# Decoder layer, first group of steps: head 0 split on ScalarE and VectorE, x transposed by token halves, zero matmuls ahead, weight preparation and three loads moved to later steps

## The chip, the cores and the metric

The kernel runs on one core of a Trainium2 chip. The metric is the time of one execution in microseconds (us) on the device. Before the change the median of 3 runs is 598.96 us (598.8 to 600.06).

## The reference

Sixteen sequences of 128 tokens, 256 features each, go through one decoder layer. All is float32.

```python
x = x + attn(_layernorm(x), w_qkv, w_o)               # 16 heads of 128
x = x + xattn(ctx, ctx, _layernorm(x), ssm_kernel, D) # head_dim 8, causal convolution of k*v, gated by q
x = x + ffn(_layernorm(x), weight, bias)              # one 256x256 linear layer with binarised weights

# attn, per sequence and head:
q, k, v = split(x @ w_qkv)
probs   = softmax(q @ k.T / sqrt(128))
out     = concat(probs @ v over heads) @ w_o
# as the reference writes it, the value step is einsum('bhqk,bhkd->bhkd', probs, v):
# v[k, d] is multiplied by the sum over q of probs[q, k]
```

## The kernel before

**Tiling.** The 16 sequences are taken in 4 groups of 4 sequences (512 tokens). Within a group the kernel runs 16 steps, one attention head a step. The first group is written out on its own ("first"), groups 1 and 2 are a loop ("middle"), then comes "last", and "after" is the tail. The steps of a group also carry the cross attention and the linear layer of the group before.

**Precision.** A float32 product is made of three products of a coarser type: each operand is split in a high part (a Copy on ScalarE) and a low part (value minus high part, on VectorE or GpSimd). `three` (L831) issues the three matmuls, so a projection of one head (q, k or v) is 6 matmuls of 128x512.

**TensorE, one step t** (L1006 to L1033): q(t), k(t), then `output_product(t-3)`, `scores(t-1)`, `column_sums(t-2)`, v(t), with short pieces through `bank_x` between them ("ctx", "conv", "lin_w") as the table `USES` says. The product of head t-2 is thus the third piece of step t+1, behind q(t+1) and k(t+1). It waits for `vals_lo` of its head.

**ScalarE, one step t** (L540 to L561): save q(t), `probs_high(t-2)`, save k(t), pieces of `bank_x`, `exps(t-1)`, `vals_high(t-2)`, save v(t), and in the first group at even t `prep_high(t//2+2)`, then the last piece of `bank_x`.

**VectorE, one step t** (L728 to L780): `vals_low(t-3)`, row inverse and `divide(t-2)`, `probs_low(t-2)`, `row_max(t-1)`, `weigh(t-2)`, and in the first group at odd t `prep_low(t//2+2)`.

**Weights.** `prep_high(p)` and `prep_low(p)` split the v weights and the output weights of the pair of heads 2p and 2p+1: two Copies of 128x512 on ScalarE, two subtractions of 128x512 on VectorE, each subtraction behind its Copy. Pairs 0 and 1 are split before the first step, pair p (2 to 7) at step 2p-4 on ScalarE and at step 2p-3 on VectorE. The q and k weights of head h are split by GpSimd (`split_head`, L356), two operations a head. From head 2 on it waits until k(h-1) is done, and it writes the buffer of head h-2.

**Queues.** All DMAs go through SyncE's queue in program order: x of group 0, raw weights of heads 0 and 1, pairs 0 and 1, context, the small tensors, bias, x again as the residual (`x2`); then for each head its raw weights, the store of split weights of head h-2, and every second head a pair's load.

**Start.** LayerNorm moments and normalisation of x in two token halves on VectorE (the power -1/2 is GpSimd's), transposes on TensorE (`transpose_next_x`, L914), `xT_high` on ScalarE, `xT_low` on VectorE, then q(0).

Of the kernel before, what the change touches and what calls it, by code (L numbers as in the profile page):

```python
# [23 lines left out]
F32 = mybir.dt.float32  # L24
FR = mybir.dt.float32r
ALU = mybir.AluOpType
ACT = mybir.ActivationFunctionType
# [3 lines left out]
def decoder_layer(nc, x, ctx_in, w_qkv, w_o, ssm, skip, w_lin, bias, out):  # L31
    P = 128
# [57 lines left out]
    with ctx:  # L90
# [161 lines left out]
        def _(sp):  # L252
            def load_raw(h):

                after(sp, w_ready, h - 1)
                for m in range(2):
                    sp.dma_start(w_raw[:, h % 2, m], w_dram[m, :, :, h * HD:(h + 1) * HD]).then_inc(w_loaded[h % 2], 16)
# [19 lines left out]
            def load_prep(p):  # L277

                after(sp, prep_ready, 2 * (p - 1))
                loaded = prep_loaded[p % 2]  # L280
                sp.dma_start(wv_sb[:, p % 2], w_dram[2, :, :, 2 * p * HD:(2 * p + 2) * HD]).then_inc(loaded, 16)
                sp.dma_start(wo_sb[:, p % 2], wo_dram[:, 2 * p:2 * p + 2, :]).then_inc(loaded, 16)
# [8 lines left out]
            def toeplitz_part(n):  # L291

                if n == 0:
                    sp.wait_ge(pad_ready, 1)
                    sp.dma_start(pad_dram[:, :], pad_sb[0:CH, :]).then_inc(pad_stored, 16)
                elif n == 1:
                    sp.wait_ge(pad_stored, 16)
                    sp.dma_start(rows_dram[:, :, :].rearrange("l h m -> h l m"),
                                 bass.AP(pad_dram, P, [[3 * P, CH], [-1, P], [1, 2 * P]])).then_inc(rows_stored, 16)
                else:  # L300
                    sp.wait_ge(rows_stored, 16)
                    sp.dma_start(toeplitz[:, :, :], rows_dram[:, :, :]).then_inc(toeplitz_loaded, 16)

            def group(kind, g, last):
                for h in range(2, HEADS):
                    if kind == "first":
                        load_raw(h)
                        keep_head(h - 2)
                    else:
                        load_split(g, h)  # L310
                    if kind == "first" and h % 2 == 1 and h // 2 + 1 < PAIRS:
                        load_prep(h // 2 + 1)
                    if kind == "first" and h in (4, 6, 8):
                        toeplitz_part(h // 2 - 2)
                    if h == 5 and not last:
                        sp.wait_ge(xT_ready, 2 * g + 2)
                        load_x(g + 1)
                    if h == 10 and not last:
                        sp.wait_ge(x_written, bank_turn(kind, g, ("ctx", 1)))
                        sp.dma_start(ctx_sb[:, :, :], ctx_dram[g + 1]).then_inc(ctx_loaded, 16)  # L320
                if kind == "first":
                    keep_head(HEADS - 2)
                    keep_head(HEADS - 1)
                    for stored in w_stored:
                        sp.wait_ge(stored, 16 * HEADS)
                if not last:
                    load_split(g + 1, 0)
                    load_split(g + 1, 1)
                if kind != "first":
                    sp.wait_ge(y_biased, 2 * g)  # L330
                    sp.wait_ge(ln_ready[2], 2 * g)
                    sp.dma_start(x2[:, :, :], x_dram[g]).then_inc(x2_loaded, 16)
                    store_y(kind, g)

            load_x(0)
            load_raw(0)
            load_raw(1)
            load_prep(0)
            load_prep(1)
            sp.dma_start(ctx_sb[:, :, :], ctx_dram[0]).then_inc(ctx_loaded, 16)  # L340
            sp.dma_start(pad_sb[0:CH, P:3 * P], ssm).then_inc(ssm_loaded, 16)
            sp.dma_start(skip_sb[0:CH, :], skip.rearrange("(h a) -> h a", a=1)).then_inc(ssm_loaded, 16)
            sp.dma_start(lin_sb, lin_dram).then_inc(lin_loaded, 16)
            sp.dma_start(bias_sb[:, :], bias.rearrange("(a n) -> a n", a=1).partition_broadcast(P)).then_inc(y_free, 16)
            sp.dma_start(x2[:, :, :], x_dram[0]).then_inc(x2_loaded, 16)
            group("first", 0, False)
            with sp.Fori(1, LAST) as g:
                group("middle", g, False)
# [6 lines left out]
        def _(pool):  # L355
# [93 lines left out]

            power(0, 0, 0)  # L450
            power(0, 0, 1)
            split_head(0)
            split_head(1)
            group("first", 0, False)
            with pool.Fori(1, LAST) as g:
# [5 lines left out]
        @block.scalar  # L461
        def _(act):
            def xT_high(g):
                for c in range(KC):
                    act.wait_ge(xT_done, 2 * g + c + 1)
                    after(act, v_done, g * HEADS)
                    nc.scalar.activation(xT_hi[:, c], bank_qk[c][:, :], ACT.Copy).then_inc(xT_hi_ready, 1)

            def save_qk(g, h, m):

# [69 lines left out]
            def group(kind, g, last):  # L540
                for t in range(HEADS):
                    if kind != "after":
                        save_qk(g, t, 0)
                    read_bank(kind, g, (t, 0))
                    if runs(kind, t - 2):
                        probs_high(g, t - 2)
                    if kind != "after":
                        save_qk(g, t, 1)
                    read_bank(kind, g, (t, 1))
                    read_bank(kind, g, (t, 2))  # L550
                    if runs(kind, t - 1):
                        exps(g, t - 1)
                    if t == HEADS - 1 and not last:
                        xT_high(g + 1)
                    if runs(kind, t - 2):
                        vals_high(g, t - 2)
                    if kind != "after":
                        save_v(g, t)
                    if kind == "first" and t % 2 == 0 and t // 2 + 2 < PAIRS:
                        prep_high(t // 2 + 2)  # L560
                    read_bank(kind, g, (t, 3))  # L561

            xT_high(0)
            prep_high(0)
            prep_high(1)
            group("first", 0, False)
            with act.Fori(1, LAST) as g:
                group("middle", g, False)
# [5 lines left out]
        def _(dve):  # L574
# [24 lines left out]
                ln_moments(0, n, x_in, s)  # L599

            def xT_low(g):
                for c in range(KC):
                    dve.wait_ge(xT_hi_ready, 2 * g + c + 1)
                    nc.vector.tensor_tensor(xT_lo[:, c], bank_qk[c][:, :], xT_hi[:, c].bitcast(F32),
                                            ALU.subtract).then_inc(xT_ready, 1)

            def row_max(g, h):
                dve.wait_ge(scores_done, g * HEADS + h + 1)
# [203 lines left out]
            ln1_moments(0, 1)  # L812
            ln_normalise(0, 0, x_in, 0)
            ln_normalise(0, 0, x_in, 1)
            xT_low(0)
            prep_low(0)
            prep_low(1)
# [12 lines left out]
        def _(pe):  # L830
# [3 lines left out]
                nc.tensor.matmul(out_, a_hi, b_lo, start=False, stop=False)  # L834
                return nc.tensor.matmul(out_, a_lo, b_hi, start=False, stop=stop)  # L835

            def transpose_chunk(o, src, c, tiles=range(NB)):

                for b in tiles:
                    last = nc.tensor.transpose(o[:, b * P:(b + 1) * P], src[:, b, c * P:(c + 1) * P], ident[:, :])  # L840
                return last

            def transpose_half(s):

                for c in range(KC):
                    for b in range(2):
                        last = nc.tensor.transpose(bank_x[:, (2 * c + b) * P:(2 * c + b + 1) * P],
                                                   ln[:, 2 * s + b, c * P:(c + 1) * P], ident[:, :])
                return last

            def project_qk(kind, g, h, m):

                if m == 0 and kind == "first":
                    pe.wait_ge(w_ready, h + 1)
                elif m == 0:
                    pe.wait_ge(w_back[h % 2], (g - 1) * 16 * HEADS + 32 * (h // 2 + 1))
                after(pe, qk_ready[m], g * HEADS + h)
                for c in range(KC):
                    if h == 0 and m == 0:
                        pe.wait_ge(xT_ready, 2 * g + c + 1)  # L860
                    last = three(bank_qk[m][:, :], w_hi[:, h % 2, m, c], w_lo[:, h % 2, m, c],
                                 xT_hi[:, c], xT_lo[:, c], c == 0, c == KC - 1)
                last.then_inc(qk_done[m], 1)
# [47 lines left out]
                                 wo_hi[:, h], wo_lo[:, h], False, h == HEADS - 1 and b % 2 == 1)  # L911
                last.then_inc(att_done, 1)

            def transpose_next_x(g):  # L914

                for s in range(2):
                    pe.wait_ge(ln_ready[0], 2 * g + s + 1)
                    for c in range(KC):
                        if s == 0:
                            after(pe, qk_ready[c], g * HEADS)  # L920
                        last = transpose_chunk(bank_qk[c], ln, c, range(2 * s, 2 * s + 2))
                        if s == 1:
                            last.then_inc(xT_done, 1)

            def back_to_tokens(tiles):

# [106 lines left out]
                    write_bank(kind, g, (t, 3))  # L1033

            pe.wait_ge(consts_ready, 5)
            transpose_next_x(0)
            group("first", 0, False)
            with pe.Fori(1, LAST) as g:
                group("middle", g, False)
# [25 lines left out]
```

## Time and profile before

| | value |
|---|---|
| median of 3 runs | 598.96 us (598.8 to 600.06) |
| the profiled execution | 598.62 us |
| its span | 596.6 us |
| TensorE busy | 551.0 us, 92% of the span |
| VectorE busy | 395.7 us, 66% |
| ScalarE busy | 319.6 us, 54% |
| GpSimd busy | 202.6 us, 34% |
| granted TensorE clock, mean | 0.971 |

PE is TensorE's matmuls and PEld its weight loads, DVE is VectorE, ACT is ScalarE, POOL is GpSimd, SPq is SyncE's queue. The span runs from the first to the last instruction; the profiled execution took 2.0 us more than its span. A matmul record's duration contains the fill of the array, so consecutive starts, not durations, tell the rate. A granted clock of 1.00 in a row is 2.4 GHz, 0.50 is 1.2 GHz.

### The profile page before, as it was taken

To read this page: it belongs to the slowest core of one execution; us is meant where nothing else is said; L and a number is where in the kernel's file an instruction comes from. 1 tells how busy PE (TensorE), PEld (TensorE's weight loads), DVE (VectorE), ACT (ScalarE), POOL (GpSimd) and SP (SyncE) were. 2 spreads that over 40 slices of the span, in tenths; PEclk is the share of its full clock that TensorE was granted. 3 is DMA by queue.
4 is the path that set the end of the run, shared out by engine and by line. 5 is a ranking of instruction groups with operands and counts; after the bars stand their busy time and mean duration, and the time that the engine had idled before them with its cause. 6 is when DMAs were issued, how large, how long until landed. Compare 5 with 4: busy or idle time off the path is not lost.

```text
span 596.6 us, 9940 instructions
## 1 busy us (share of the span) xinstructions
PE 551.0 (92%) x3272; PEld 485.7 (81%) x3272; DVE 395.7 (66%) x789; ACT 319.6 (54%) x954; POOL 202.6 (34%) x324
## 2 busy tenths in 40 slices
PE   3999999999998999999998999999998899997294
PEld 2788889898887789898887789898887789886193
DVE  6466565555678885645778984655669885655964
ACT  3666666655556565555565565646565565654100
POOL 4433476320143355300133454300024554003831
PEclk9999999999998999999998999999999999999686
DMA  8898442032321322133221322123221222200001
GB/s 254 285 304 315 151 154 85 36 107 72 106 71 58 91 65 71 36 110 100 95 83 35 105 70 70 35 73 107 96 77 40 71 70 71 91 18 1 0 1 35
DMA packets 42821, 55.44 MB, mean 93 GB/s; under 512 B 3328, under 2 KB 26272, under 8 KB 42656
## 3 DMA queue, kind: packets, MB, share of 16 engines
q1 hardware_dynamic: 42784, 54.97, 28.4%
q8 instruction: 20, 0.33, 0.2%
q14 instruction: 17, 0.14, 0.1%
HBM read 44.45 MB, written 12.61 MB: 96 GB/s over the span
## 4 chain that ended last, share of the span: by engine, by line
PE 66%; DVE 21%; ACT 6%; issue 3%; DMA 1%; POOL 1%; SPq 0%; DVEq 0%; ACTq 0%
PE bank_s L882 7%; DVE kv_mem L233 5%; PE bank_o L833 4%; PE bank_o L835 4%; PE bank_o L834 4%; PE bank_q L833 3%; PE bank_q L835 3%; PE bank_q L834 3%; PE bank_v L834 3%; PE bank_v L833 3%; PE bank_v L835 3%; PE bank_k L835 3%; PE bank_k L833 3%; PE bank_k L834 3%; PE bank_x L954 3%
## 5 line engine op out<-in xcount | busy, mean ns | idle before, releaser
L481 ACT ACTIVATE probs<-bank_s,neg_max 128x128 f32<-128x128 f32 x256 | 90.6, 367 | 116.3 <-DVE neg_max L609 116.3
L373 POOL TENSOR_TENSOR rstd<-veps,minus_half 128x2 f32<-128x2 f32 x24 | 19.1, 794 | 207.9 <-DVE veps L587 207.9
L390 POOL TENSOR_TENSOR kv_mem<-ctx_T 128x256 f32<-128x256 f32 (+7 forms) x128 | 63.5, 532 | 72.8 <-PE bank_x L956 38.7
L609 DVE TENSOR_REDUCE neg_max<-bank_s 128x4 f32<-128x512 f32 x64 | 44.1, 689 | 63.8 <-PE bank_s L882 63.7
L833 PE MATMUL bank_o<-wo_hi,vals_hi 128*128 128x256 f32 x256 | 74.6, 291 | 9.9 <-DVE vals_lo L637 9.9
L625 DVE TENSOR_TENSOR probs_lo<-probs,probs_hi 128x512 fp32r<-128x512 f32 x64 | 51.9, 811 | 44.1 <-ACT probs_hi L489 43.8
L637 DVE TENSOR_TENSOR vals_lo<-v_sb,vals_hi 128x512 fp32r<-128x512 f32 x64 | 45.9, 717 | 41.0 <-ACT vals_hi L499 41.0
L835 PE MATMUL bank_o<-wo_hi,vals_lo 128*128 128x256 f32 x256 | 72.5, 283 | 0.0
L834 PE MATMUL bank_o<-wo_lo,vals_hi 128*128 128x256 f32 x256 | 72.3, 282 | 0.0
L882 PE MATMUL bank_s<-qk 128*128 128x128 f32 x512 | 69.3, 279 | 0.6 <-ACT probs L481 0.6
L882 PEld LDWEIGHTS bank_s<-qk 128*128 128x128 f32 x512 | 64.5, 196 | 1.1 <-issue 1.0
L833 PEld LDWEIGHTS bank_o<-wo_hi,vals_hi 128*128 128x128 f32 x256 | 48.5, 190 | 14.7 <-DVE vals_lo L637 13.5
L489 ACT ACTIVATE probs_hi<-probs 128x512 fp32r<-128x512 f32 x64 | 40.5, 632 | 32.8 <-DVE probs L620 32.1
L233 POOL TENSOR_TENSOR gated<-conv,ln_T 128x256 f32<-128x256 f32 (+7 forms) x56 | 33.9, 650 | 59.3 <-ACT ln_T L538 32.5
L833 PE MATMUL bank_q<-xT_hi,w_hi 128*128 128x512 f32 x128 | 52.3, 409 | 1.1 <-POOL w_lo L368 1.1
L481 ACT ACTIVATION_READ_ACCUMULATOR probs<-bank_s,neg_max 128x1 f32 x256 | 52.2, 204 | 0.0
L833 PE MATMUL bank_k<-xT_hi,w_hi 128*128 128x512 f32 x128 | 52.1, 407 | 0.0
L833 PE MATMUL bank_v<-xT_hi,wv_hi 128*128 128x512 f32 x128 | 50.7, 396 | 0.0
L835 PE MATMUL bank_q<-xT_hi,w_lo 128*128 128x512 f32 x128 | 50.6, 395 | 0.0
L834 PE MATMUL bank_q<-xT_lo,w_hi 128*128 128x512 f32 x128 | 50.4, 394 | 0.0
L835 PE MATMUL bank_k<-xT_hi,w_lo 128*128 128x512 f32 x128 | 50.3, 393 | 0.0
L834 PE MATMUL bank_v<-xT_lo,wv_hi 128*128 128x512 f32 x128 | 50.3, 393 | 0.0
(110 smaller groups left out, 1351.3 us busy)
## 6 DMA issues: line engine op xcount, KB each, us to landing
w_hi<-split_weights SPq DMA_DIRECT2D x48, 256.0 KB, 2.6
w_lo<-split_weights SPq DMA_DIRECT2D x48, 256.0 KB, 2.9
w_raw<-in_L_attn_w_qkv SPq DMA_DIRECT2D x32, 128.0 KB, 2.9
split_weights<-w_hi SPq DMA_DIRECT2D x16, 256.0 KB, 2.8
split_weights<-w_lo SPq DMA_DIRECT2D x16, 256.0 KB, 3.1
inputs<-in_x SPq DMA_DIRECT2D x8, 256.0 KB, 3.7
gated<-in_L_attn_w_qkv SPq DMA_DIRECT2D x8, 256.0 KB, 4.1
gated<-in_L_attn_w_o SPq DMA_DIRECT2D x8, 256.0 KB, 5.4
```

Source lines behind the costliest of these rows:

```text
L233: last = eng.tensor_tensor(o[:, :, i:CI, i], pc[:, :, OFF[i]:OFF[i] + CI - i], qc[:, :, i:i + 1].to_broadcast([P, KC * CH, CI - i]), ALU.mult)
L373: nc.gpsimd.tensor_tensor(rstd[:, k, 2 * s:2 * s + 2], veps[:, k, 2 * s:2 * s + 2], minus_half[:, 0:2], ALU.pow).then_inc(ln_rstd[k], 1)
L390: last = nc.gpsimd.tensor_tensor(o, k_i.to_broadcast([P, KC, QH * NB, CI - i]), k_j, ALU.mult)
L481: last = nc.scalar.activation(probs[:, b], bank_s[:, b * SEQ:(b + 1) * SEQ], ACT.Exp, bias=neg_max[:, h % 2, b:b + 1], accum_out=row_sum[: ...
L489: nc.scalar.activation(probs_hi[:, h % 2], probs[:, :, :], ACT.Copy).then_inc(probs_hi_ready, 1)
L609: nc.vector.tensor_reduce(out=neg_max[:, h % 2], in_=bank_s[:, :].rearrange("p (b k) -> p b k", b=NB), op=ALU.max, axis=AX.X, negate=True) ...
L625: nc.vector.tensor_tensor(probs_lo[:, h % 2], probs[:, :, :], probs_hi[:, h % 2].bitcast(F32), ALU.subtract).then_inc(probs_lo_ready, 1)
L637: nc.vector.tensor_tensor(vals_lo[:, :], v_sb[:, h % VBUF], vals_hi[:, :].bitcast(F32), ALU.subtract).then_inc(vals_lo_ready, 1)
L833: nc.tensor.matmul(out_, a_hi, b_hi, start=start, stop=False)
L834: nc.tensor.matmul(out_, a_hi, b_lo, start=False, stop=False)
L835: return nc.tensor.matmul(out_, a_lo, b_hi, start=False, stop=stop)
L882: last = nc.tensor.matmul(bank_s[:, s], qk[:, 0, r, s], qk[:, 1, r, s], start=True, stop=True)
```

## The change

- Head 0's q and k weights are split by ScalarE (high) and VectorE (low, between the normalisation and `xT_low`) instead of GpSimd; GpSimd waits for this before it splits head 1.
- The transposes of x fill a bank with one token half (both feature chunks) instead of a bank with one feature chunk (both halves). ScalarE and VectorE read a bank as soon as its half is there. q(0) waits for both halves at once. This holds for all four groups.
- `warm` issues matmuls of zeros into `bank_s`: 12 before the first half's transposes of group 0, 3 before the second's, 5 behind.
- `prep_high(1)` moves from ahead of the steps to step 0, and `prep_high` of pairs 2 to 7 from steps 0, 2, ... 10 to steps 1, 3, ... 11. `prep_low` stays where it is.
- Pair 0 is loaded before head 1's raw weights. The context is loaded at h = 5 of SyncE's loop, bias and residual at h = 12.

```diff
@@ SyncE, group(), h from 2 to 15
+                    if h == 5 and kind == "first":
+                        sp.dma_start(ctx_sb[:, :, :], ctx_dram[0]).then_inc(ctx_loaded, 16)
+                    if h == 12 and kind == "first":
+                        sp.dma_start(bias_sb[:, :], bias.rearrange("(a n) -> a n", a=1).partition_broadcast(P)
+                                     ).then_inc(y_free, 16)
+                        sp.dma_start(x2[:, :, :], x_dram[0]).then_inc(x2_loaded, 16)
@@ SyncE, start
             load_x(0)
             load_raw(0)
+            load_prep(0)
             load_raw(1)
-            load_prep(0)
             load_prep(1)
-            sp.dma_start(ctx_sb[:, :, :], ctx_dram[0]).then_inc(ctx_loaded, 16)
...
-            sp.dma_start(bias_sb[:, :], bias.rearrange("(a n) -> a n", a=1).partition_broadcast(P)).then_inc(y_free, 16)
-            sp.dma_start(x2[:, :, :], x_dram[0]).then_inc(x2_loaded, 16)
@@ GpSimd, start
-            split_head(0)
+            pool.wait_ge(w_ready, 1)
             split_head(1)
@@ ScalarE
-                for c in range(KC):
-                    act.wait_ge(xT_done, 2 * g + c + 1)
+                for s in range(2):
+                    act.wait_ge(xT_done, 2 * g + s + 1)
                     after(act, v_done, g * HEADS)
-                    nc.scalar.activation(xT_hi[:, c], bank_qk[c][:, :], ACT.Copy).then_inc(xT_hi_ready, 1)
+                    nc.scalar.activation(xT_hi[:, :, 2 * s * P:(2 * s + 2) * P],
+                                         bank_qk[s][:, :].rearrange("p (c t) -> p c t", c=KC),
+                                         ACT.Copy).then_inc(xT_hi_ready, 1)
...
-                    if kind == "first" and t % 2 == 0 and t // 2 + 2 < PAIRS:
+                    if kind == "first" and t == 0:
+                        prep_high(1)
+                    if kind == "first" and t % 2 == 1 and t // 2 + 2 < PAIRS:
                         prep_high(t // 2 + 2)
                     read_bank(kind, g, (t, 3))
+            act.wait_ge(w_loaded[0], 32)
+            nc.scalar.activation(w_hi[:, 0], w_raw[:, 0], ACT.Copy).then_inc(w_hi_ready, 1)
             xT_high(0)
             prep_high(0)
-            prep_high(1)
@@ VectorE, start (xT_low is changed to halves as xT_high is)
             ln_normalise(0, 0, x_in, 1)
+            dve.wait_ge(w_hi_ready, 1)
+            nc.vector.tensor_tensor(w_lo[:, 0].rearrange("p m c n -> p (m c n)"),
+                                    w_raw[:, 0].rearrange("p m c n -> p (m c n)"),
+                                    w_hi[:, 0].rearrange("p m c n -> p (m c n)").bitcast(F32),
+                                    ALU.subtract).then_inc(w_ready, 1)
             xT_low(0)
@@ TensorE
+                if h == 0 and m == 0:
+                    pe.wait_ge(xT_ready, 2 * g + 2)
                 for c in range(KC):
-                    if h == 0 and m == 0:
-                        pe.wait_ge(xT_ready, 2 * g + c + 1)
...
+            def warm(count):
+                for _ in range(count):
+                    nc.tensor.matmul(bank_s[:, :], zero_r[:, :].to_broadcast([P, P]),
+                                     zero_r[:, :].to_broadcast([P, 512]), start=True, stop=True)
...
+            def transpose_next_x(g, warming=(0, 0)):
                 for s in range(2):
+                    warm(warming[s])
                     pe.wait_ge(ln_ready[0], 2 * g + s + 1)
+                    after(pe, qk_ready[s], g * HEADS)
+                    transpose_half(s, bank_qk[s]).then_inc(xT_done, 1)
...
-            transpose_next_x(0)
+            transpose_next_x(0, (12, 3))
+            warm(5)
```

## Rows read from the trace of the kernel before

**Rows 1.** The page, the chain that ended last: shares of the span by engine.

```profile
PE 66%; DVE 21%; ACT 6%; issue 3%; DMA 1%; POOL 1%; SPq 0%; DVEq 0%; ACTq 0%
```

**Rows 2.** What TensorE waited for, the first group (0 to 160 us).

```profile
PE bank_q L840 <- DVE ln L593: 8.5, 2, 7.0
PE bank_c L891 <- DVE probs_lo L625: 1.2, 2, 0.8
...
PE bank_x L840 <- ACT ctx_T L538: 0.6, 1, 0.6
```

**Rows 3.** Timeline of the start: start us, duration us, engine, line, instruction.

```profile
6.08 0.73 DVE L593 TENSOR_SCALAR ln<-inputs,mv,rstd 128x256 f32<-128x256 f32 x2
...
7.00 1.03 POOL L365 TENSOR_TENSOR w_hi<-w_raw,zero 128x512 fp32r<-128x512 f32 x1
7.07 2.45 DVE L593 TENSOR_SCALAR ln<-inputs,mv,rstd 128x256 f32<-128x256 f32 x2 [0.26 <-POOL rstd L373]
...
8.12 1.26 POOL L368 TENSOR_TENSOR w_lo<-w_raw,w_hi 128x512 fp32r<-128x512 f32 x1
...
11.54 0.68 DVE L604 TENSOR_TENSOR xT_lo<-bank_k,xT_hi 128x512 fp32r<-128x512 f32 x1
...
17.86 0.39 PE L833 MATMUL bank_q<-xT_hi,w_hi 128*128 128x512 f32 x1
```

**Rows 4.** Windows: stretch, its length, busy us (instructions) by engine, clock, DMA.

```profile
11.77:15.75 3.98, 3.98 (x10) 3.11 (x10) 2.92 (x6) 2.29 (x5) 0.00 (x0) 1.00 0.94 317
15.75:17.86 2.11, 2.11 (x10) 1.74 (x9) 0.00 (x0) 0.60 (x1) 0.28 (x1) 1.00 1.09 383
```

**Rows 5.** Timeline of ScalarE at the even step 6, where a pair's preparation stands.

```profile
59.69 0.61 ACT L494 ACTIVATE v_sb<-bank_v 128x512 f32<-128x512 f32 x1
60.16 0.65 ACT L504 ACTIVATE wv_hi<-gated 128x512 fp32r<-128x512 f32 x1
60.68 0.65 ACT L506 ACTIVATE wo_hi<-gated 128x512 fp32r<-128x512 f32 x1
```

**Rows 6.** Timeline of step 5, TensorE: v(5), and the product of head 3.

```profile
49.68 0.40 PE L833 MATMUL bank_v<-xT_hi,wv_hi 128*128 128x512 f32 x1
...
53.78 0.28 PE L833 MATMUL bank_o<-wo_hi,vals_hi 128*128 128x256 f32 x1
```

**Rows 7.** Timeline of step 5, ScalarE: the first exp, and saving v(5).

```profile
50.14 0.37 ACT L481 ACTIVATE probs<-bank_s,neg_max 128x128 f32<-128x128 f32 x1 [1.51 <-DVE neg_max L609]
...
52.05 0.61 ACT L494 ACTIVATE v_sb<-bank_v 128x512 f32<-128x512 f32 x1
```

**Rows 8.** Timeline of steps 5 and 6, VectorE.

```profile
50.62 0.68 DVE L702 TENSOR_TENSOR wv_lo<-gated,wv_hi 128x512 fp32r<-128x512 f32 x1
51.22 0.68 DVE L706 TENSOR_TENSOR wo_lo<-gated,wo_hi 128x512 fp32r<-128x512 f32 x1
52.20 0.69 DVE L637 TENSOR_TENSOR vals_lo<-v_sb,vals_hi 128x512 fp32r<-128x512 f32 x1 [0.30 <-ACT vals_hi L499]
...
54.40 1.21 DVE L625 TENSOR_TENSOR probs_lo<-probs,probs_hi 128x512 fp32r<-128x512 f32 x1 [0.70 <-ACT probs_hi L489]
```

**Rows 9.** Timeline of GpSimd: the high part of head 7's split.

```profile
54.02 1.04 POOL L365 TENSOR_TENSOR w_hi<-w_raw,zero 128x512 fp32r<-128x512 f32 x1 [4.02 <-PE bank_k L835]
```

**Rows 10.** Timeline of TensorE: a product that waited, in group 1 and group 3.

```profile
182.46 0.39 PE L833 MATMUL bank_o<-wo_hi,vals_hi 128*128 128x256 f32 x1 [2.13 <-DVE vals_lo L637]
...
470.75 0.39 PE L833 MATMUL bank_o<-wo_hi,vals_hi 128*128 128x256 f32 x1 [1.54 <-DVE vals_lo L637]
```

**Rows 11.** Windows from a late product to the v projection behind it.

```profile
182.46:186.93 4.47, 4.47 (x23) 4.38 (x24) 2.83 (x5) 1.12 (x3) 0.00 (x0) 0.62 0.16 61
200.04:202.93 2.89, 2.89 (x23) 2.80 (x23) 2.16 (x7) 1.12 (x2) 0.00 (x0) 1.00 0.90 290
```

**Rows 12.** Timeline of steps 11 and 12: a conv bank read and the next one written.

```profile
98.17 0.43 ACT L538 ACTIVATE conv<-bank_x 128x288 f32<-128x288 f32 x1
...
98.85 0.41 PE L954 MATMUL bank_x<-kv_mem,toeplitz 128*128 128x144 f32 x2
```

More of the change, by code:

```diff
@@ L601, in xT_low @@
             def xT_low(g):
[L602 to L605, printed above, removed]
+                for s in range(2):
+                    t = slice(2 * s * P, (2 * s + 2) * P)
+                    dve.wait_ge(xT_hi_ready, 2 * g + s + 1)
+                    nc.vector.tensor_tensor(xT_lo[:, :, t], bank_qk[s][:, :].rearrange("p (c t) -> p c t", c=KC),
+                                            xT_hi[:, :, t].bitcast(F32), ALU.subtract).then_inc(xT_ready, 1)
             def row_max(g, h):
@@ L835, in three, with transpose_chunk, transpose_half @@
                 return nc.tensor.matmul(out_, a_lo, b_hi, start=False, stop=stop)
-            def transpose_chunk(o, src, c, tiles=range(NB)):
-                for b in tiles:
+            def transpose_chunk(o, src, c):
+                for b in range(NB):
                     last = nc.tensor.transpose(o[:, b * P:(b + 1) * P], src[:, b, c * P:(c + 1) * P], ident[:, :])
                 return last
-            def transpose_half(s):
+            def transpose_half(s, o=bank_x):
                 for c in range(KC):
                     for b in range(2):
-                        last = nc.tensor.transpose(bank_x[:, (2 * c + b) * P:(2 * c + b + 1) * P],
+                        last = nc.tensor.transpose(o[:, (2 * c + b) * P:(2 * c + b + 1) * P],
                                                    ln[:, 2 * s + b, c * P:(c + 1) * P], ident[:, :])
@@ L912, in output_product @@
                 last.then_inc(att_done, 1)
-            def transpose_next_x(g):
+            def warm(count):
[3 more added lines that the diff above has]
+            def transpose_next_x(g, warming=(0, 0)):
                 for s in range(2):
+                    warm(warming[s])
                     pe.wait_ge(ln_ready[0], 2 * g + s + 1)
[L918 to L923, printed above, removed]
+                    after(pe, qk_ready[s], g * HEADS)
+                    transpose_half(s, bank_qk[s]).then_inc(xT_done, 1)
             def back_to_tokens(tiles):
```

## The prediction

> **What bounds the kernel now.** I began with the chain that ended last: two thirds of it are TensorE [rows 1], so time is won or lost where TensorE stands still or runs slowly. Next the list of what TensorE waited for in the first group, the only one most edits touch. It holds the start (8.5 us on the normalised x), two waits of `column_sums` of 0.8 and about 0.4 us, and one of 0.6 us for a context bank [rows 2]. Everything else in the first group is back to back, so a step (some 6.9 us) is worth exactly what TensorE issues in it. Then I read the timelines of the start and of step 5, to see what ends each wait and how much room each hidden piece has.
>
> The reader should see two things. At the start the second half's normalisation takes 2.45 us where the first takes 0.73: it lies under GpSimd's split of head 0 [rows 3]. And the first matmuls run at half rate: 10 records in the 3.98 us from 11.77 on, a start each 0.43 us, and 10 in the next 2.11 us, a start each 0.23 us. The granted clock says 1.00 in both [rows 4], so here the spacing of the matmuls tells the level (1.2, then 2.4 GHz) and the column does not.
>
> **The start.** GpSimd no longer splits head 0, so the second normalisation takes 0.73 us and ends at 7.8 instead of 9.52. VectorE puts head 0's low part behind it (0.69 us like its other 128x512 subtractions, to about 8.45), the high part having been made by ScalarE while it idled. The transposes of the first half are done by then, ScalarE's Copy of the half too. The second half: transposes 7.95 to 8.6, Copy (0.6) to 9.3, subtraction (0.68) to 10.0, q(0) at 10.2 instead of 11.77: 1.55 us won. Were GpSimd's old split itself the limit, it would have been ready at 9.38 [rows 3], so the path was x all along. The 12, 3 and 5 zero matmuls fill the time in which TensorE waited: 12 at 0.43 are 5.1 us, from about 2 to 7, the time the first half is ready. They cost nothing as long as they end by then.
>
> With TensorE busy from 2 us the clock should be up when q(0) starts. The 18 matmuls of step 0 took from 11.77 to 17.86, 6.09 us [rows 3, 4]; at 0.227 each they take 4.1: 2.0 us won. Bounds: 0, if zeros don't raise it, to 2.3. I take 2.0, because in the nearest row the rise at 15.75 came behind matmuls without a break since 11.77, and the zeros too run without a break, from 2 to 7. Start in all: 3.55 us (1.5 to 4).
>
> **Loads.** Context, bias and residual (512, 128 and 512 KB) leave a queue that moves about 317 GB/s [rows 4], so everything behind them lands up to 3.6 us sooner: head 0's stored weights, which GpSimd awaits before head 2, and pairs 2 and 3. That ends ScalarE's waits for pairs, behind which the second `column_sums` wait (0.4 us) stood. The context at h = 5 is issued near 26 us and read near 59; bias and residual at h = 12, near 85, are read beyond 140. SyncE's queue issues the three behind raw weights and stores that are needed a step on, and what stands behind them there is for the next head again: nothing. Head 1's raw weights land behind pair 0, some 2 us later; its split then ends near 11 and q(1) is at 14.3: hidden. The context bank's wait of 0.6 us goes too, as step 6 loses the two Copies ahead of it on ScalarE [rows 5]. Won: 1.0 us. If the pairs came late all the same, 0.4 of it would stay lost.
>
> **Halves in later groups.** Same sizes, same order on all engines, and `xT_low` has v, product and column sums between it and q(0). At worst 0.1 us each, three times: I take 0.
>
> **The preparation moved to odd steps.** This is the costly part. VectorE's `prep_low` stands at odd steps, right behind `weigh`, and used to find its high parts a step old. Now ScalarE makes them in the same step, behind `save_v`. At step 5 `save_v` starts at 52.05 [rows 7]; behind it a Copy follows each 0.5 us [rows 5]: `wv_hi` 52.55 to 53.2, `wo_hi` to 53.7. VectorE, which did the two subtractions from 50.62 on, now waits until 53.2: `wv_lo` to 53.85, `wo_lo` 53.8 to 54.45, and `vals_lo` of head 3 from 54.4 to 55.1 instead of 52.20 to 52.89 [rows 8]. TensorE wants it for the product at 53.78 [rows 6]. The slack was 0.9 us, the delay is 2.2: a stall of 1.35 us, bare. Queued behind `vals_lo` on VectorE are divide, `probs_low` (read by `column_sums`) and `row_max`; on TensorE, all of the step.
>
> On top of this comes GpSimd. It starts its split when k(t+1) is done: 54.02, 0.24 behind the slot of the product [rows 9], in the middle of `wo_lo`. The row at 54.40 shows what such a meeting costs: `probs_lo` takes 1.21 instead of 0.69 and ends 0.55 after GpSimd's operation [rows 8, 9]. So GpSimd, asking first, goes when `wo_lo` ends (54.45 to 55.5), `vals_lo` ends at 56.0, and the stall is 2.25 us. Then the divide waits for GpSimd's low part (to 57.3), `probs_lo` ends near 59.2, and `column_sums`, due at 58.6, waits 0.6 to 1.0 more: 3.0 us a step. The Trainium skill, "SBUF — State Buffer", section "SBUF: two separate sides", calls the port that VectorE and GpSimd share an exclusive lock held for the whole instruction; by it the stall is 2.25, without it 1.35, and the row of 1.21 us agrees.
>
> Last, the clock. A wait of 2.13 us for `vals_lo` at 182.46 [rows 10] was followed by a stretch at a mean clock of 0.62: 4.47 us for what took 2.89 at 1.00 [rows 11], 1.58 more. It was so at all three such waits of 2.13 us; the one of 1.54 [rows 10] was not followed by it. In the slow stretch the `column_sums` wait is covered, so a step costs 2.25 + 1.6 = 3.85.
>
> - Steps 3, 5, 7, 9: 1.35, 3.0 or 3.85 each. At step 9 GpSimd has context products as well, which stretch VectorE's operations singly; I leave it at the same.
> - Step 11: four banks of conv give the product room, so it doesn't stall; but ScalarE reads the bank (98.17) behind two more Copies, at 99.25, and the next conv, at 98.85 [rows 12], waits until 99.65: 0.8.
> - Step 1: there is no product yet; the same delay meets `column_sums(0)`. From q(1) at 14.3: scores(0) end at 17.9, exps at 20.4, `save_v` and Copies at 21.9, `wo_lo` 22.7, divide 23.5, `probs_lo` 24.9; TensorE is there at 22.9: 2.1, or 3.3 with both GpSimd operations between. Before it was 0.8 [rows 2]: 1.3, 2.5, or 4.1 with the clock.
> - Step 0 (pair 1): VectorE waits before its first `row_max`, which comes later anyway: nothing.
>
> **Sum**, against the profiled execution's 598.62 us (span 596.6 and 2.0 around it): won 3.55 + 1.0 = 4.55. Lost with meetings but no slow clock: 4 x 3.0 + 0.8 + 2.5 = 15.3, net +10.75, 609.4. With a slow clock each time: 4 x 3.85 + 0.8 + 4.1 = 20.3, net +15.75, 614.4. I take the clock to fall after about half of the five stalls: 611.9. The median is 0.34 us above the profiled execution: 612.
>
> **Rivals.**
> - *The stalls stay bare* (GpSimd never gets between the subtractions): 4 x 1.35 + 0.8 + 1.3 - 4.55 = +2.95, 601.6. For it: VectorE's operations follow each other by 0.6 us and may not let go. Against: the margin by which GpSimd asks first is some 0.4 us.
> - *Faster: the delay doesn't reach TensorE.* The place is `vals_lo` at steps 4, 6, 8 and 10. If `wo_hi` ended 1.35 us sooner than worked out, no product would wait and the start's gain stands: 594.1. Only step 11 speaks for it, where two conv pieces lie between v and the product; in the other steps there are 2.7 us, q and k alone (v(5) starts at 49.68 and takes 1.37) [rows 6], and the chain needs over 4 from the end of v(5). With half that shortening it breaks even.
> - *The clock always falls* (614.4) or *never* (609.4): within my case.
> - *Zeros don't raise the clock*: 2.0 us more on any case.
>
> **Chances.** Meetings with some slow clock, 609 to 616: 0.6. Bare or nearly bare stalls, 600.5 to 608: 0.27. Within 0.2% (1.2 us, about what this measurement can tell from no change): 0.04. Faster: 0.09. The range 601 to 616 leaves out the faster case, no change and the extremes, 2 in 10. Likeliest case's own range: 609 to 616.
>
> **What would show it.** q(0) near 10.2 and q(1) near 14.3 us, with matmuls 0.23 apart. At steps 1, 3, 5, 7 and 9 VectorE idle behind `weigh` for ScalarE's `wv_hi`, some 2 us each; the list of TensorE's waits with products waiting for `vals_lo` four more times, 1.3 to 2.3 us each; `vals_lo` behind GpSimd's `w_hi`; a clock under 1.00 between 20 and 90 us. The end of the first group near 12 us later than before less the start's gain. It is wrong if `vals_lo` comes before its product, or if VectorE doesn't wait for `wv_hi`.

## The result

The changed kernel takes 611.17 us (median of 4 runs, 610.52 to 611.93), beside 599.18 us (598.8 to 600.06) for the kernel before: a ratio of 1.0194, 95% interval 1.0177 to 1.0211. It is 12 us slower. The forecast was 612, with the range 601 to 616. The profiled execution took 610.68 us, its span is 608.5 us and its mean granted clock 0.965.

**Where the time went.** The start of `scores(h)` on TensorE marks each step (first record of the matmuls `bank_s<-qk` in the timelines of both kernels, us):

| h | before | after | later by | added in this step |
|---|---|---|---|---|
| 0 | 20.59 | 17.05 | -3.54 | -3.54 |
| 1 | 25.57 | 22.03 | -3.54 | 0 |
| 2 | 33.98 | 34.01 | 0.03 | +3.57 |
| 3 | 41.45 | 43.26 | 1.81 | +1.78 |
| 4 | 48.32 | 50.85 | 2.53 | +0.72 |
| 5 | 55.62 | 60.55 | 4.93 | +2.40 |
| 6 | 64.28 | 68.61 | 4.33 | -0.60 |
| 7 | 71.14 | 77.88 | 6.74 | +2.41 |
| 8 | 78.01 | 85.60 | 7.59 | +0.85 |
| 9 | 85.61 | 95.61 | 10.00 | +2.41 |
| 10 | 93.97 | 103.99 | 10.02 | +0.02 |
| 11 | 103.85 | 114.82 | 10.97 | +0.95 |
| 14 | 128.33 | 139.29 | 10.96 | 0 |

The start wins 3.54 us. Steps 1 to 11 lose 14.5, net of 1.2 us won in rows 3 and 6 of the table: waits of 0.34 us (`column_sums`) and 0.61 us (context bank) are gone there, and each had made its row 0.6 us longer. From there to the end of attention in the last group nothing more is added (550.28 and 561.05 us for the last sum onto the residual, 10.77 later). The tail adds 1.1 us; its code is the same, and the granted clock in it differs from stretch to stretch.

What TensorE waited for up to 175 us, the view of [rows 2] for the changed kernel (total us, times, longest):

```profile
PE bank_o L847 <- DVE vals_lo L646: 8.6, 4, 2.2
PE bank_c L905 <- DVE probs_lo L634: 3.8, 3, 2.8
PE bank_s L931 <- POOL ident L423: 1.9, 1, 1.9
PE bank_x L971 <- ACT conv L543: 0.7, 1, 0.7
PE bank_q L847 <- DVE xT_lo L613: 0.4, 1, 0.4
```

Four output products (`output_product` on TensorE) now wait for `vals_lo`; before, none did in the first group. The 0.6 us for the context bank is gone, and one conv bank waits 0.7. The same view of VectorE says why, up to 120 us:

```profile
DVE wv_lo L711 <- ACT wv_hi L509: 18.5, 7, 3.4
```

Seven pairs, seven waits for a Copy of the same step. That line does not exist in the kernel before.

Step 5 in the timelines of VectorE, ScalarE, GpSimd and TensorE, the counterpart of [rows 6 to 9] (start us, duration us, instruction, idle before it and its releaser):

```profile
55.73 0.69 DVE L711 TENSOR_TENSOR wv_lo<-gated,wv_hi 128x512 fp32r<-128x512 f32 x1 [2.50 <-ACT wv_hi L509]
56.34 0.68 DVE L715 TENSOR_TENSOR wo_lo<-gated,wo_hi 128x512 fp32r<-128x512 f32 x1
56.94 1.53 DVE L646 TENSOR_TENSOR vals_lo<-v_sb,vals_hi 128x512 fp32r<-128x512 f32 x1
...
58.59 1.56 DVE L629 TENSOR_TENSOR probs<-probs,row_inv 128x512 f32<-128x512 f32 x1
...
54.58 0.60 ACT L499 ACTIVATE v_sb<-bank_v 128x512 f32<-128x512 f32 x1
55.05 0.65 ACT L509 ACTIVATE wv_hi<-gated 128x512 fp32r<-128x512 f32 x1
55.57 0.65 ACT L511 ACTIVATE wo_hi<-gated 128x512 fp32r<-128x512 f32 x1
...
56.55 1.38 POOL L368 TENSOR_TENSOR w_hi<-w_raw,zero 128x512 fp32r<-128x512 f32 x1 [4.13 <-PE bank_k L849]
58.00 1.60 POOL L371 TENSOR_TENSOR w_lo<-w_raw,w_hi 128x512 fp32r<-128x512 f32 x1
...
58.62 0.36 PE L847 MATMUL bank_o<-wo_hi,vals_hi 128*128 128x256 f32 x1 [2.15 <-DVE vals_lo L646]
```

The reader should see two delays on top of each other. VectorE idles 2.50 us behind `weigh` until `wv_hi` is there. Then GpSimd, which started while `wo_lo` ran, holds `vals_lo` up: it takes 1.53 instead of 0.69 us and ends 0.54 after GpSimd's operation (56.55 + 1.38 = 57.93). The divide meets GpSimd's next operation in the same way, 1.56 instead of 0.69.

The start, the counterpart of [rows 3]:

```profile
1.89 5.20 PE L931 MATMUL bank_s<-zero_r 128*128 128x512 f32 x12 [1.89 <-POOL ident L423]
...
5.89 0.73 DVE L601 TENSOR_SCALAR ln<-inputs,mv,rstd 128x256 f32<-128x256 f32 x2
6.89 0.74 DVE L601 TENSOR_SCALAR ln<-inputs,mv,rstd 128x256 f32<-128x256 f32 x2 [0.26 <-POOL rstd L376]
6.92 0.60 PE L861 MATMUL bank_q<-ident,ln 128*128 128x128 f32 x4
7.27 0.90 PE L931 MATMUL bank_s<-zero_r 128*128 128x512 f32 x3
...
7.54 0.68 DVE L825 TENSOR_TENSOR w_lo<-w_raw,w_hi 128x512 fp32r<-128x512 f32 x1
...
10.12 0.48 PE L847 MATMUL bank_q<-xT_hi,w_hi 128*128 128x512 f32 x1 [0.41 <-DVE xT_lo L613]
...
14.32 0.39 PE L847 MATMUL bank_q<-xT_hi,w_hi 128*128 128x512 f32 x1
```

The second normalisation takes 0.74 us. The twelve zero matmuls run at half rate nearly to their end (5.20 us), the three behind them at full rate, and so does everything from q(0) at 10.12 to q(1) at 14.32. The zeros are not quite free: the first half of x is normalised at 6.62 (5.89 + 0.73), and its transposes start at 6.92, behind the twelfth zero matmul.

### The profile page after: what moved, and what is told of

Read it like the earlier page. It is cut to its first block, busy times and chain, and to the rows that moved or that the text cites. A ratio compares the mean times of both kernels' runs of the same rounds, so it can differ in the third digit from the quotient of the medians.

```text
span 608.5 us, 9981 instructions
## 1 busy us (share of the span) xinstructions
PE 559.1 (92%) x3292; PEld 490.8 (81%) x3292; DVE 399.8 (66%) x790; ACT 320.6 (53%) x955; POOL 202.0 (33%) x322
## 4 chain that ended last, share of the span: by engine, by line
PE 64%; DVE 24%; ACT 8%; issue 3%; POOL 0%; DVEq 0%; ACTq 0%; POOLq 0%
PE bank_s L896 8%; DVE kv_mem L233 5%; PE bank_o L847 4%; PE bank_o L849 4%; PE bank_o L848 4%; PE bank_q L847 3%; PE bank_q L849 3%; PE bank_q L848 3%; PE bank_v L848 3%; PE bank_v L847 3%; PE bank_v L849 3%; ACT probs L486 3%; PE bank_k L849 3%; PE bank_k L847 3%; PE bank_k L848 3%
## 5 line engine op out<-in xcount | busy, mean ns | idle before, releaser
L634 DVE TENSOR_TENSOR probs_lo<-probs,probs_hi 128x512 fp32r<-128x512 f32 x64 | 50.1, 782 | 42.4 <-ACT probs_hi L494 42.1
L646 DVE TENSOR_TENSOR vals_lo<-v_sb,vals_hi 128x512 fp32r<-128x512 f32 x64 | 48.6, 760 | 39.7 <-ACT vals_hi L504 39.7
L629 DVE TENSOR_TENSOR probs<-probs,row_inv 128x512 f32<-128x512 f32 x64 | 50.0, 781 | 2.2
L849 PE MATMUL bank_v<-xT_hi,wv_lo 128*128 128x512 f32 x128 | 50.6, 395 | 0.0
```

The lines of the kernel that those rows point to most:

```text
L629: nc.vector.tensor_tensor(probs[:, :, :], probs[:, :, :], inv, ALU.mult).then_inc(divided, 1)
L634: nc.vector.tensor_tensor(probs_lo[:, h % 2], probs[:, :, :], probs_hi[:, h % 2].bitcast(F32), ALU.subtract).then_inc(probs_lo_ready, 1)
L646: nc.vector.tensor_tensor(vals_lo[:, :], v_sb[:, h % VBUF], vals_hi[:, :].bitcast(F32), ALU.subtract).then_inc(vals_lo_ready, 1)
```

## Experiments

The kernel before itself scatters by 4 to 5 us among executions side by side (597.74 to 601.68 beside the first four kernels, 596.48 to 601.35 beside the next four). So each kernel is told by its median beside that of the kernel before taken with it, and the mechanism is read from its profile. Kernels named "even" have the preparation back at its old steps.

### ScalarE's preparation back at even steps

```diff
+                    if kind == "first" and t % 2 == 0 and t // 2 + 2 < PAIRS:
+                        prep_high(t // 2 + 2)
-                    if kind == "first" and t == 0:
-                        prep_high(1)
-                    if kind == "first" and t % 2 == 1 and t // 2 + 2 < PAIRS:
-                        prep_high(t // 2 + 2)
...
             prep_high(0)
+            prep_high(1)
```

> The changed kernel with ScalarE's preparation of pairs back at its old places (pair 1 ahead of the steps, pairs 2 to 7 at even steps); all else of the change stays. Theory (VectorE waits in the same step for what ScalarE makes in it): the 14.5 us lost between step 1 and step 11 vanish and the start's gain stays, 599.2 - 4.5 = 594.7 us, no product waits for vals_lo in the first 120 us. Rival (the later loads or the half-wise transposes cost part of it): above 597 us, with waits left in the first group.

Measured: 596.82 us beside 600.38, ratio 0.9947 (0.9917 to 0.9978). No product waits for `vals_lo` in the first group. `scores(14)` starts at 126.00 us, 13.3 earlier than in the changed kernel. So one edit of the change carries the whole loss; the rest of it is worth 2.3 us at that point, not 4.5. Of the 2.2 us between them, 1.2 are a new wait, at step 4:

```profile
43.85 0.63 ACT L509 ACTIVATE wv_hi<-gated 128x512 fp32r<-128x512 f32 x1 [1.57 <-DMA gated<-in_L_attn_w_o]
```

ScalarE waits for pair 4's weights, and `column_sums(4)` waits 0.91 us behind it. The steps run sooner, the transfers don't. Another 0.60 us is the context bank's wait, which is back at 60.04 us. It is gone in odd_only, where only the preparation is moved, so that gain belongs to the odd steps and not to the loads. The last 0.5 us is the start, where q(0) comes at 10.62 instead of 10.12, because here the zeros hold up the transposes:

```profile
1.88 5.49 PE L930 MATMUL bank_s<-zero_r 128*128 128x512 f32 x12 [1.88 <-POOL ident L423]
...
5.80 0.73 DVE L600 TENSOR_SCALAR ln<-inputs,mv,rstd 128x256 f32<-128x256 f32 x2
...
7.16 0.86 PE L860 MATMUL bank_q<-ident,ln 128*128 128x128 f32 x4
```

The first half of x is ready at 6.53, and its transposes start at 7.16. The same twelve zero matmuls took 4.59 to 5.49 us in the nine profiles that have them, according to when the clock rose.

### The move alone, in the kernel before

The diff is the reverse of the one above, applied to the kernel before.

> The kernel before with only ScalarE's preparation moved (pair 1 at step 0, pairs 2 to 7 at odd steps). Theory: step 0 begins as before and the loss stands alone, 599.2 + 14 = 613 us (612 to 615), four product waits of 2.1 to 2.2 us. Rival (the loss needs the other edits, such as the earlier start or the moved loads): under 608 us.

Measured: 616.65 us beside 600.38, ratio 1.0262 (1.0221 to 1.0302). Expected was 613, 615 at most; it lost 16.3 us instead of 14. `scores(14)` starts 17.8 us later than before. The four product waits are 2.15, 2.15, 2.12 and 2.15 us, as in the changed kernel. It loses 3 us more than that one because `column_sums(0)` waits 3.91 us and because two of its four product waits are followed by a slow clock; in the changed kernel none of the four is. The same wait at step 5, from the windows of 4.5 us behind it, first of this kernel:

```profile
64.14:68.64 4.50, 4.50 (x25) 4.50 (x26) 2.55 (x3) 1.72 (x3) 0.99 (x1) 0.62 0.44 148
```

and of the changed kernel, where 31 matmuls start in it instead of 25:

```profile
58.62:63.12 4.50, 4.50 (x31) 4.05 (x32) 3.52 (x5) 1.60 (x3) 0.98 (x1) 1.00 0.48 166
```

### VectorE a step later instead

```diff
-                        if t % 2 == 1 and t // 2 + 2 < PAIRS:
-                            prep_low(t // 2 + 2)
+                        if t % 2 == 0 and t > 0 and t // 2 + 1 < PAIRS:
+                            prep_low(t // 2 + 1)
```

> The changed kernel with VectorE's prep_low of pairs 2 to 7 one step later, at even steps 2 to 12, so that its high parts are a step old again; ScalarE stays at odd steps. Theory (VectorE's wait within the step is the loss): some 595 to 597 us, VectorE waits no more for wv_hi behind weigh. Rival (two more Copies on ScalarE at an odd step are too many wherever VectorE stands): above 604 us. Subtractions at even steps meet GpSimd and the linear layer's preparation, which could cost 1 or 2 us.

Measured: 597.83 us beside 600.38, ratio 0.9965 (0.9943 to 0.9987). ScalarE does its Copies at the odd steps as in the changed kernel, and nearly all of the loss is gone: `scores(14)` at 127.07. One product still waits, 0.69 us, and the conv bank of step 11 its 0.69. `scores(14)` is 1.1 us later than in even_again. So some 12 of the 13.3 us come from a producer and its consumer in the same step, and about 1 from the two more Copies at an odd one.

### GpSimd's split kept from between the subtractions

```diff
                 after(pool, qk_done[1], h - 1)
+                if h > 4:
+                    pool.wait_ge(vals_lo_ready, h - 4)
```

> The changed kernel with GpSimd's split of head h (5 and up) waiting for vals_lo of head h-5, so that it can't come between wo_lo and vals_lo. Theory (GpSimd's w_hi holds up vals_lo by 0.9 us at steps 4, 6, 8 and 10): the four product waits shrink from 2.15 to some 1.25 us; the split then meets divide and probs_low, and column_sums waits more, so the time falls less, to 609 to 610.5 us. Rival (vals_lo is late for ScalarE alone): product waits stay at 2.1 and the time at 611.

Measured: 604.39 us beside 600.38, ratio 1.0072 (1.0049 to 1.0095). The product waits shrink as expected, and step 5 reads:

```profile
55.35 0.69 DVE L648 TENSOR_TENSOR vals_lo<-v_sb,vals_hi 128x512 fp32r<-128x512 f32 x1
...
56.16 0.69 DVE L631 TENSOR_TENSOR probs<-probs,row_inv 128x512 f32<-128x512 f32 x1
...
56.17 1.58 POOL L370 TENSOR_TENSOR w_hi<-w_raw,zero 128x512 fp32r<-128x512 f32 x1 [5.35 <-DVE vals_lo L648]
```

The four waits are 1.31, 1.31, 1.28 and 1.31 us instead of 2.15. The time fell more than expected: `scores(14)` starts 5.2 us earlier than in the changed kernel, 1.3 a pair instead of 0.2 to 0.6. The expectation had the divide wait for GpSimd; in fact the divide starts 0.01 us first (56.16 and 56.17, and so at all four steps), GpSimd's operation takes 1.58 instead of 1.04, and the `column_sums` waits from step 4 on vanished too.

### Toeplitz transfers later

```diff
-                    if kind == "first" and h in (4, 6, 8):
-                        toeplitz_part(h // 2 - 2)
+                    if kind == "first" and h in (4, 8, 10):
+                        toeplitz_part((4, 8, 10).index(h))
```

> The kernel of even_again, in whose profile ScalarE waited 1.6 us at step 4 for pair 4's weights and column_sums then 0.9 us; here the 2 MB store and the 2 MB load of the Toeplitz rows are issued at h = 8 and 10 of SyncE's loop instead of 6 and 8. Theory (the start's gain runs into a late transfer): that load lands before step 4 needs it, step 4 to 5 takes 7.3 us as before the change instead of 8.5, and the time is 1.2 us under even_again. Rival (bandwidth is short whatever the order): scores(5) no sooner, same time as even_again.

Measured: 596.32 us beside 599.42, ratio 0.9938 (0.9919 to 0.9958). Pair 4's Copies follow `save_v` at once, and step 4 to 5 takes 7.30 us instead of 8.49:

```profile
41.85 0.60 ACT L499 ACTIVATE v_sb<-bank_v 128x512 f32<-128x512 f32 x1
42.33 0.65 ACT L509 ACTIVATE wv_hi<-gated 128x512 fp32r<-128x512 f32 x1
```

`scores(14)` is at 124.99. The 1.0 us is plain in the profile; between the medians it cannot be told from the scatter.

### Without the zeros

```diff
-            transpose_next_x(0, (12, 3))
-            warm(5)
+            transpose_next_x(0)
```

> The kernel of even_again without the 20 matmuls of zeros. Theory (they raise the clock before the first projection): q(0) starts at the same 10.6 us, its matmuls 0.43 us apart until some 4 us on, scores(0) start 2.0 us later (19.5 instead of 17.5). As step 4 then waits less for pair 4, the time rises by 1 to 2 us only. Rival (zeros don't count): scores(0) at 17.5, same time.

Measured: 598.78 us beside 599.42, ratio 0.9994 (0.9981 to 1.0007). q(0) starts at 10.50, `scores(0)` at 19.41 instead of 17.52. TensorE's timeline shows the spacing change by itself, from 0.43 to 0.23 us:

```profile
10.50 0.76 PE L846 MATMUL bank_q<-xT_hi,w_hi 128*128 128x512 f32 x1 [1.50 <-DVE xT_lo L612]
...
14.05 0.63 PE L848 MATMUL bank_k<-xT_hi,w_lo 128*128 128x512 f32 x1
14.48 0.53 PE L846 MATMUL bank_k<-xT_hi,w_hi 128*128 128x512 f32 x1
14.85 0.39 PE L847 MATMUL bank_k<-xT_lo,w_hi 128*128 128x512 f32 x1
15.08 0.40 PE L848 MATMUL bank_k<-xT_hi,w_lo 128*128 128x512 f32 x1
```

From q(0) to `scores(0)` it takes 8.91 us here and 6.90 in even_again: matmuls of zeros raise the clock as data do, and that is worth 2.0 us. At `scores(14)` 1.6 us of it are left. Against the kernel before, the two stand at 0.9994 and 0.9947, 2.8 us apart and on different chips, where 1 to 2 us were expected.

### Loads as before

```diff
             load_raw(0)
-            load_prep(0)
             load_raw(1)
+            load_prep(0)
             load_prep(1)
+            sp.dma_start(ctx_sb[:, :, :], ctx_dram[0]).then_inc(ctx_loaded, 16)
...
```

Left out of the diff: bias and residual go back behind `lin_sb`, and the issues at h = 5 and 12 are taken out.

> The kernel of even_again with context, bias and residual loaded ahead of the loop and pair 0 behind head 1's raw weights, as before the change. Theory (the later loads hide a late store of head 0's split weights, and make pair 4 late): GpSimd's split of head 2 starts near 17.5 instead of 15, q(2) waits up to 0.5 us, but pair 4 lands about 1.6 us sooner and the 0.9 us wait goes: time within 0.7 us of even_again. Rival (the loads are worth 1 us, as predicted): 1 us or more above even_again.

Measured: 599.98 us beside 599.42, ratio 1.0002 (0.9988 to 1.0015), some 3 us over even_again. Expected was 0.7 at most; the rival, 1 us or more, is right. What waits on ScalarE and on TensorE up to 40 us:

```profile
ACT wv_hi L506 <- DMA gated<-in_L_attn_w_o: 7.5, 3, 6.5
```

```profile
PE bank_q L843 <- ACT qk L475: 3.9, 1, 3.9
```

At step 0 ScalarE stands 6.5 us on pair 2's weights. Queued behind that Copy is the save of q(1), and q(2) waits for it 3.95 us. q(2) and k(2) then run at half rate (0.43 us apart), which costs another 2.5 us. In the kernel before the same wait was 2.1 us and hidden, for its step 0 came later. With the preparation at even steps, an earlier start without the later loads is worth nothing.

### Head 0 split by GpSimd again

The diff puts `split_head(0)` back on GpSimd and takes the two operations off ScalarE and VectorE.

> The kernel of even_again with head 0's weights split by GpSimd again. Theory (GpSimd's split holds up the second normalisation): that normalisation takes 2.45 instead of 0.73 us, q(0) starts near 11.7 instead of 10.6, scores(0) 1.1 us later. The time rises by 0 to 1.1 us, for the same late transfer takes some of it. Rival (the split's place doesn't matter): q(0) at 10.6.

Measured: 598.30 us beside 599.42, ratio 0.9970 (0.9949 to 0.9992). q(0) starts at 11.60 and `scores(0)` at 18.48, 0.96 later than in even_again, and the second normalisation is as it was before the change:

```profile
6.92 2.46 DVE L598 TENSOR_SCALAR ln<-inputs,mv,rstd 128x256 f32<-128x256 f32 x2 [0.27 <-POOL rstd L376]
```

The expectation that the late transfer takes some of this back was wrong: ScalarE waits 2.50 us for pair 4 instead of 1.57, `column_sums(4)` 1.85 us instead of 0.91, and `scores(14)` is 1.75 us later. Pair 4's Copy starts 1.7 us later than there (45.58 against 43.85); what delays its transfer is not shown.

### Transposes by chunk again, and the kernel beside it

Both are kernels with the later Toeplitz transfers. In the first the transposes, `xT_high`, `xT_low` and q(0)'s wait go by feature chunk as before the change.

```diff
+                        for b in range(2 * s, 2 * s + 2):
+                            last = nc.tensor.transpose(bank_qk[c][:, b * P:(b + 1) * P],
+                                                       ln[:, b, c * P:(c + 1) * P], ident[:, :])
...
+                    if h == 0 and m == 0:
+                        pe.wait_ge(xT_ready, 2 * g + c + 1)
```

> The kernel of even_late_toeplitz with the transposes, xT_high, xT_low and q(0)'s wait by feature chunk again, as before the change. Theory (q(0) starts with one chunk, so the halves buy ScalarE and VectorE an earlier start but make q(0) wait for both, and the two cancel): q(0) starts within 0.2 us of that kernel's 10.39 less its later inputs, and the time is the same within 0.3 us. Rival (the halves are part of the start's gain): q(0) 0.5 us or more later.

> even_late_toeplitz once more, beside chunks_again on the same chip. Expected 3 us under the kernel before (ratio 0.993 to 0.996), q(0) near 10.4.

Measured: by chunk 595.71 us, ratio 0.9936 (0.9914 to 0.9958); by half 596.20 us, ratio 0.9949 (0.9929 to 0.9968); the kernel before 599.38. The times are the same within their scatter. The profiles differ a little: q(0) starts 6.23 us behind VectorE's first look at x by chunk (3.54 to 9.77), and 6.63 by half (3.63 to 10.26). But 0.25 of these 0.4 us are the zeros': the first transposes start 3.44 us behind the first look by half, after the last zero matmul, and 3.19 by chunk, where they waited for x. even_old_loads has the halves and no such delay (3.19 too), and its q(0) comes 6.45 us behind the first look. So the halves cost some 0.2 us at the start, as expected: ScalarE and VectorE begin sooner, but q(0) then waits for the last subtraction instead of the one before it. Single profiles of the same start by halves, with zeros, lie between 6.45 and 7.22 us, so this is a reading of rows and not of medians.

Both are faster than the two kernels of this case, by 0.5 to 0.6% against the one before.

## Why the prediction was right, and where it was not

- **The start** (3.55 us): 3.54. Normalisation 0.74 as worked out, q(0) at 10.12 (10.2 worked out), q(1) at 14.32 (14.3). even_no_zeros shows the clock's 2.0 us. The prediction had the zeros cost nothing as long as they end in time; they ended some 0.2 us late here and 0.5 late in even_again, so the 3.54 is not certain from one execution to the next. The Trainium skill, "TensorE: Matmul & The Clock Gate", section "What's actually happening", names activity as what releases the throttled clock. For zeros as operands this case agrees: 0.23 us a matmul from q(0) on with them, 0.43 without.
- **Loads** (1.0 us won): its two parts came as worked out, the context bank's wait (0.6) went and `column_sums` lost its 0.34; together they are 1.2 us. The first is the preparation's doing, as odd_only shows. And the term is mis-sized for what the edit carries. Pairs that come late were put at 0.4 us; in even_old_loads they are a wait of 3.95 us and a slow clock behind it, as with an earlier start the same transfers are late for ScalarE, and q(2) is behind them. That is measured with the preparation at even steps only.
- **Halves** (0): some 0.2 us lost at the start, inside the 3.54.
- **Same-step wait for the high parts**: right. At step 5 VectorE idles 2.50 us behind `weigh`, the product waits 2.15 us and step 5 grows by 2.40 (2.25 worked out). The bare stall was put at 1.35; pool_behind shows 1.31. low_later and even_again confirm the cause, odd_only that it needs nothing else of the change.
- **GpSimd's meeting**: right in its order, GpSimd between `wo_lo` and `vals_lo`, and right in its size: `vals_lo` took 1.53 us at all four steps, and 0.69 in pool_behind, where GpSimd comes behind it. The Trainium skill, "SBUF — State Buffer", section "SBUF: two separate sides", calls the shared port an exclusive lock held for the whole instruction; the row of 1.53 us, which ends 0.54 behind GpSimd's operation, agrees.
- **`column_sums` behind it** (0.6 to 1.0 at every pair): 0.45 and 0.58 at steps 4 and 8, none at 6 and 10, where a linear or a conv piece stands in front of `scores`.
- **The clock** is the step that failed. The prediction says that the clock fell behind all three waits of 2.13 us in the kernel before. It fell behind two; the third shows 1.00:

```profile
454.24:458.74 4.50, 4.50 (x30) 4.12 (x31) 3.77 (x7) 1.72 (x6) 0.00 (x0) 1.00 0.13 50
```

  The forecast took the slow clock after about half of the five stalls. It came after one of the five, the longest:

```profile
25.88:30.38 4.50, 4.50 (x13) 3.57 (x14) 3.79 (x8) 2.63 (x10) 0.00 (x0) 0.64 0.98 308
```

- **Step 1** (2.5, or 4.1 with the clock): +3.57, the wait 2.80 (3.3 worked out) and a slow clock behind it. **Step 11** (0.8): a wait of 0.69 and a step 0.95 longer.
- **The sum.** Losses of 20.3 us with the slow clock each time and 15.3 without were worked out, and 17.8 taken. Measured are 14.5 net of the 1.2 that is counted under the loads, so 15.7: 3.6 at step 1, 11.2 at the four pairs (12.0 worked out without the clock), 0.95 at step 11. That is close to the sum without the clock, and 2.1 less than the one taken. On the other side stand 1.1 us in the tail that no term had. So the profiled execution came out 1.2 us from its forecast (611.9), and the median 0.8 from 612, partly by luck: two misses have opposite signs.

Open: why the same wait of 2.15 us is followed by a slow clock in one place and not in another. And the tail's 1.1 us: that it is the clock is argued from its windows, not shown by a run.

## What to carry to other kernels

When a piece of work is moved in one engine's order, look up in the other engine's order what waits for it: a Copy moved one step later cost about 1 us where VectorE followed a step behind (low_later) and 13 where it did not, as its reader stood in the same step, ahead of what TensorE needed next. An earlier start is worth only what the transfers behind it can follow; look for the load that was hidden by the old start. Filler matmuls ahead of a transpose must end before its input is ready at the slow rate too, or they take back part of what they give. And when GpSimd and VectorE meet, work out which of them comes first: with GpSimd kept behind `vals_lo`, the four waits of 2.15 us shrank to 1.3.

## What the runs showed that was not expected

- In the twelve profiles, a product waited 2.07 to 2.17 us for `vals_lo` 44 times. Behind 25 of these the granted clock fell (0.62 to 0.67 over the next 4.5 us), behind 19 it stayed at 1.00. Ahead of the tail, all four waits of 2.8 us and more were followed by a slow clock, and none of the product and `column_sums` waits from 1.28 to 1.85 us was.
- In the last three groups, where the clock had fallen behind the group's wait of 2.1 us, the next product that waited did so for 0.7 to 1.1 us; where it had not fallen, for 1.5. A slow stretch gives a part of its time back; that VectorE catches up in it is argued, not shown.
